# The down products of a MoE feed-forward layer: every chunk as three rounded and low parts, none as one plain f32 product

## The chip, the cores and the metric

One Trainium2 chip, eight cores. Each core computes two of the 16 sequences (128 tokens of 256 features) from start to end; the cores exchange nothing. The metric is the device time in microseconds of the slowest core.

## What is computed

Two decoder layers, each with a self-attention, a cross-attention and a feed-forward part, six parts in all (A to F below), each with a layer norm ahead of it and its result added to x. The change lies in the last part, F, a mixture of 16 experts of 176 hidden units with a shared one of 352. Cut to what matters:

```python
h1 = jnp.einsum('td,eid->tei', xt, W1)
h3 = jnp.einsum('td,eid->tei', xt, W3)
g = jax.nn.silu(h1) * h3 * combine[:, :, None]
y = jnp.einsum('tei,edi->td', g, W2)
z = jax.nn.silu(xt @ Ws1.T) * (xt @ Ws3.T) @ Ws2.T
return (y + z).reshape(shape)
```

All experts are computed for all tokens; `combine` is zero for those that a token does not use. Everything is f32. The products with W2 and Ws2 are the down products.

## The kernel before

**Precision.** A f32 value can go through TensorE plain, or as `fp32r`, a rounded form. Where the kernel uses the rounded form it writes an operand as a high part (the value copied to `fp32r`) and a low part (the value minus the high part), and a product as three: high x high, high x low and low x high. They are accumulated in PSUM like any other.

**Stage F.** The 3168 units (352 shared, 16 x 176) are cut into nine blocks of 352, b = 0 to 8, and for the down products into 25 chunks of 128 units. A chunk belongs to the block that ends it, so `CHUNKS_OF` is 2, 3, 3, 3, 2, 3, 3, 3, 3. The weights of a block lie in one SBUF piece `f{b}`: 1408 columns for h1 and h3, then 256 columns for each chunk of the down product. For each block:

1. ACT rounds the hidden weights to the high half of `f_parts`, h1 and h3 apart (`round_hidden`, 704 columns each), and VectorE subtracts to get the low half, in three parts of 704, 352 and 352 columns (`hidden_rest`, L372). For blocks 0 to 2 GpSimd does this, in stages D and E (`REST_ON_POOL`, L134). `f_parts` has three buffers.
2. TensorE makes h1 and h3 (`hidden_f`, L819), six products each of 352 columns. The hidden products of h1 need only the first part of the low half, those of h3 the other two.
3. ACT makes `f_silu` (L1153), VectorE multiplies to `f_g` in two halves (`gated`, L1579).
4. TensorE transposes `f_g` to PSUM, one transpose of 128 columns for each chunk (`transposes_f`, L847).
5. ACT copies the first chunk of the transposed result to `f_gT`, plain, and the other one or two to `f_g_hi` (`gated_hi`, L1138). VectorE subtracts to get `f_g_lo` of those others (`gated_lo`, L1618).
6. ACT rounds the down weights of those others to `w_hi` (`round_weights`, L908), GpSimd subtracts to get `w_lo`, one instruction of 256 columns for each chunk (`rest_of_weights`, L1192, L1197). `w_hi` and `w_lo` have three buffers of four chunks, filled in the order of the list `SPLITS` (L125), which has stage C's weights first, then D's, then F's; F's entry says how many chunks of a block are split.
7. TensorE makes the down product (`down_f`, L860) into `y`, the first 256 columns of PSUM bank 1: the first chunk plain, the others in three parts. With three chunks that is one plain product and six of `fp32r`.

**The order.** Every engine's order is written out by hand, with semaphores between them:

- TensorE, for b = 0 to 8: hidden h1 of b, down of b-3, transposes of b-2, hidden h3 of b; then transposes 7, down 6, transposes 8, down 7, down 8.
- VectorE: after the gate's small operations `gated(0)` and `gated(1)`, then for b = 2 to 8: low part 0 of block b+1, `gated(b-1)`, `gated_lo(b-2)`, low parts 1 and 2 of block b+1 (for b = 2, where `gated(1)` is already done, `gated_lo(0)` alone stands in the middle); at the end `gated(8)`, `gated_lo(7)`, `gated_lo(8)`.
- ACT: round h1 weights of b+2, `f_silu` of b, round h3 weights of b+2, `gated_hi(b-2)`, `round_weights` of b (from b = 3; the first three rounds stand in stage E).
- GpSimd: the low parts of the down weights of blocks 0 and 1 in stage E; then it waits for `comb` (L1615, the experts' factors) and does those of blocks 2 to 8, each when its `w_hi` is there.

The weights have landed long before; there is no load in the loop of stage F.

Of the kernel before, what the change touches and what calls it, by code (L numbers as in the profile page):

```python
# [15 lines left out]
F32R = mybir.dt.float32r  # L16
# [5 lines left out]
ALU = mybir.AluOpType  # L22
# [3 lines left out]
P = 128  # L26
B, S, D = 16, 64, 256
CORES = 8
NB = B // CORES
T = NB * S  # L30
# [10 lines left out]
BLOCKS_F = UNITS_F // WIDE_F  # L41
ENDS_F = [(b + 1) * WIDE_F // P if b < BLOCKS_F - 1 else CHUNKS_F for b in range(BLOCKS_F)]
CHUNKS_OF = [end - start for start, end in zip([0] + ENDS_F, ENDS_F)]
HIDDEN_F = 2 * KC * WIDE_F
# [43 lines left out]
class Narrow:  # L88
# [24 lines left out]
    def column(self, c):  # L113
# [9 lines left out]

WIDE_C = ("c_shared", "c_g0", "c_u0", "c_g1", "c_u1")
SPLITS = ([(name, GROUP, D, 0) for name in WIDE_C] + [(f"d{g}", GROUP, 1024, 768) for g in range(GROUPS_D)]  # L125
          + [(f"f{b}", CHUNKS_OF[b] - 1, D, 0) for b in range(BLOCKS_F)])
SPLIT_D = len(WIDE_C)
SPLIT_F = SPLIT_D + GROUPS_D
SPLIT_BUFS = 3
# [22 lines left out]
def decoder(nc, A, out):  # L152
    ctx = ExitStack()
    with ctx:
# [6 lines left out]
        ps = ctx.enter_context(nc.psum_tensor("ps", [P, 8, 512], F32))  # L161
# [26 lines left out]
        def ar(name, shape, dt=F32):  # L188
            return areas.enter_context(nc.sbuf_tensor(name, shape, dt))
# [37 lines left out]

        f_silu, f_g = ar("f_silu", [P, 2, WIDE_F]), ar("f_g", [P, CHUNKS_F * P])
        f_n_hi, f_n_lo = ar("f_n_hi", [P, KC, T], F32R), ar("f_n_lo", [P, KC, T], F32R)
        f_g_hi, f_g_lo = ar("f_g_hi", [P, 2, 2 * T], F32R), ar("f_g_lo", [P, 2, 2 * T], F32R)  # L230
        f_gT = ar("f_gT", [P, 2, T])
        g_score, g_mask, g_pick = ar("g_score", [P, E_MOE]), ar("g_mask", [P, E_MOE + 4]), ar("g_pick", [P, E_MOE])
        g_top, g_rank, g_cmp, g_eq = ar("g_top", [P, 4]), ar("g_rank", [P, 4]), ar("g_cmp", [P, 4, 4]), ar("g_eq", [P, 4, 4])
        g_top8, g_left = ar("g_top8", [P, 8]), ar("g_left", [P, E_MOE + 4])
# [45 lines left out]
        def w(name, lo, hi):  # L280
            reg, at, _ = PIECES[name]
            return region[reg][:, at + lo:at + hi]
# [4 lines left out]

        def split_src(n):
            name, chunks, step, first = SPLITS[n]
            at = HIDDEN_F + D if n >= SPLIT_F else 0  # L290
            return w(name, at, at + chunks * step).rearrange("p (c s) -> p c s", s=step)[:, :, first:first + D]

        def split_buffer(n, lasting, of_c):
# [5 lines left out]
        def split_hi(n):  # L299
            return split_buffer(n, w_hi, (g1_hi, c_w_hi))  # L300

        def split_lo(n):
            return split_buffer(n, w_lo, (g1_lo, c_w_lo))
# [9 lines left out]
        y = ps[:, 1, 0:D]  # L313
# [14 lines left out]
        def rests_done(n, c):  # L328

            return sum(chunks for _, chunks, _, _ in SPLITS[:n]) + c + 1  # L330
# [85 lines left out]
        def _(pe):  # L416
            def mm(o, lhsT, rhs, start, stop):
                return pe.matmul(o, lhsT, rhs, start=start, stop=stop, skip_group_check=True)  # L418
# [440 lines left out]

            def down_f(b):  # L860

                split = range(CHUNKS_OF[b] - 1)
                hi, lo = ([t[:, b % 2, i * T:(i + 1) * T] for i in split] for t in (f_g_hi, f_g_lo))
                pe.wait_ge(w_hi_done, SPLIT_F + b + 1)
                pe.wait_ge(f_ghi, b + 1)
                mm(y, f_gT[:, b % 2, :], w(f"f{b}", HIDDEN_F, HIDDEN_F + D), False, False)
                for i in split:
                    mm(y, hi[i], split_hi(SPLIT_F + b)[:, i, :], False, False)
                for i in split:
                    pe.wait_ge(w_lo_done, rests_done(SPLIT_F + b, i))  # L870
                    mm(y, hi[i], split_lo(SPLIT_F + b)[:, i, :], False, False)
                pe.wait_ge(f_glo, b + 1)
                for i in split:
                    final = b == BLOCKS_F - 1 and i == CHUNKS_OF[b] - 2
                    last = mm(y, lo[i], split_hi(SPLIT_F + b)[:, i, :], False, final)
                last.then_inc(y_full if final else f_down, 1)

            for b in range(BLOCKS_F):
                hidden_f(b, 0, 2, f_h1)
                if b == 0:  # L880
                    gate_f()
                if b >= 3:
                    down_f(b - 3)
                if b >= 2:
                    transposes_f(b - 2)
                hidden_f(b, 1, 4, f_h3)
            transposes_f(BLOCKS_F - 2)
            down_f(BLOCKS_F - 3)
            transposes_f(BLOCKS_F - 1)
            down_f(BLOCKS_F - 2)  # L890
            down_f(BLOCKS_F - 1)


        @block.scalar
        def _(act):
            def copy(dst, src):
                return act.activation(dst, src, ACT.Copy)  # L897
# [10 lines left out]
            def round_weights(n):  # L908

                act.wait_ge(*landing(SPLITS[n][0]))  # L910
                if n >= SPLIT_D:
                    act.wait_ge(*products_done(n - (SPLIT_D if n < SPLIT_D + SPLIT_BUFS else SPLIT_BUFS)))
                copy(split_hi(n), split_src(n)).then_inc(w_hi_done, 1)
# [224 lines left out]
            def gated_hi(b):  # L1138

                n = CHUNKS_OF[b] * T  # L1140
                act.wait_ge(f_tr, b + 1)
                if b >= 2:
                    act.wait_ge(f_down, b - 1)
                copy(f_gT[:, b % 2, :], ps[:, 6 + b % 2, 0:T])
                copy(f_g_hi[:, b % 2, 0:n - T], ps[:, 6 + b % 2, T:n]).then_inc(f_ghi, 1)

            for b in range(BLOCKS_F):
                if BUFS_F <= b + 2 < BLOCKS_F:
                    round_hidden(b + 2, 0)
                act.wait_ge(f_h1, b + 1)  # L1150
                if b >= 2:
                    act.wait_ge(f_gated, b - 1)
                act.activation(f_silu[:, b % 2, :], ps[:, 2 + b % 2, 0:WIDE_F], ACT.Silu, scale=rstd[:]).then_inc(f_silued, 1)  # L1153
                if BUFS_F <= b + 2 < BLOCKS_F:
                    round_hidden(b + 2, 1)
                if b >= 2:
                    gated_hi(b - 2)
                if b >= SPLIT_BUFS:
                    round_weights(SPLIT_F + b)
            gated_hi(BLOCKS_F - 2)  # L1160
            gated_hi(BLOCKS_F - 1)


        @block.gpsimd
        def _(pool):
# [26 lines left out]
            def rest_of_weights(n, chunks=None):  # L1192

                pool.wait_ge(w_hi_done, n + 1)

                for c in chunks or range(SPLITS[n][1]):
                    pool.tensor_tensor(split_lo(n)[:, c], split_src(n)[:, c], split_hi(n)[:, c], ALU.subtract).then_inc(w_lo_done, 1)  # L1197
                    pool.wait_ge(w_lo_done, rests_done(n, c))
# [60 lines left out]
        def _(ve):  # L1259
# [108 lines left out]
            for axis in range(2):  # L1368
                f = slice(4 * axis, 4 * axis + 4)
# [61 lines left out]
            for part in ET_ON_VE["b"]:  # L1431
                n, lo, hi = HB.parts[part]
# [185 lines left out]
            def gated_lo(b):  # L1618

                n = CHUNKS_OF[b] * T  # L1620
                ve.wait_ge(f_ghi, b + 1)
                ve.tensor_tensor(f_g_lo[:, b % 2, 0:n - T], ps[:, 6 + b % 2, T:n], f_g_hi[:, b % 2, 0:n - T], ALU.subtract).then_inc(f_glo, 1)  # L1622

            gated(1)
            for b in range(2, BLOCKS_F):
                if b + 1 < BLOCKS_F and not REST_ON_POOL[b + 1][0]:
                    hidden_rest(ve, b + 1, 0)
                if b == 2:
                    gated_lo(0)
                else:  # L1630
                    gated(b - 1)
                    gated_lo(b - 2)
                if b + 1 < BLOCKS_F:
                    for part in (1, 2):
                        if not REST_ON_POOL[b + 1][part]:
                            hidden_rest(ve, b + 1, part)
            gated(BLOCKS_F - 1)
            gated_lo(BLOCKS_F - 2)
            gated_lo(BLOCKS_F - 1)
            ve.wait_ge(y_full, 6)  # L1640
# [110 lines left out]
```

## Time and profile before

| what | us |
|---|---|
| median of three runs (lowest, highest) | 142.31 (142.24, 142.48) |
| the profiled execution | 142.32 |
| its span, first to last instruction, core 1, the slowest | 140.6 |
| spans of the eight cores | 139.6 to 140.6 |
| TensorE busy | 130.8 |
| VectorE busy | 94.6 |
| ACT busy | 78.3 |
| GpSimd busy | 60.8 |

Times in the profile count from the span's start. PE is TensorE's products, PEld its weight loads, DVE VectorE, POOL GpSimd. "x18" is a count of instructions, and the two numbers after it in a row of groups are busy time in us and the mean of one in ns, then the idle time of the engine ahead of them and what ended it. All products are recorded by one helper on line 418, transposes of stage F on line 857, and ACT's copies on line 897, so the names of the tiles tell them apart. A plain f32 product is two instructions in the trace (x2). Products are pipelined: the start of one to the start of the next says what it occupies, not its length.

### The profile page before, as it was taken

What the parts mean: (1) busy time and instruction counts of PE and PEld (TensorE: products, weight loads), DVE (VectorE), ACT (ScalarE), POOL (GpSimd) and SP (SyncE); (2) the same over time, 40 slices, a digit from 0 to 9 for tenths busy, and PEclk for the clock granted to TensorE, in tenths of its full rate; (3) what the DMA queues carried; (4) which work ended last, traced back from release to release, by engine and by line L of the source; (5) the groups of instructions that cost most, each with busy time, mean ns of one, the idle gap of its engine ahead of it and who ended that gap; (6) DMA issues with size and microseconds to landing.
All of it is one profiled execution on the core that took longest, in us unless ns stands there. A gap on an engine that the chain in (4) does not pass through costs nothing.

```text
span 140.6 us, 3084 instructions; the slowest of 8 cores (139.6 to 140.6 us)
## 1 busy us (share of the span) xinstructions
PE 130.8 (93%) x1128; PEld 108.5 (77%) x1128; DVE 94.6 (67%) x260; ACT 78.3 (56%) x156; POOL 60.8 (43%) x89
## 2 busy tenths in 40 slices
PE   6799897899989989999999999999799989999992
PEld 2176794677677569999999867998448979999891
DVE  0759769956678442768875864247825789999951
ACT  4078376788653274725126271356573999895430
POOL 4512088917990004696705300697041054244440
PEclk9999999999999999999999999999999999999999
DMA  4899999999999999999999999993000000000001
GB/s 78 235 250 282 350 321 259 297 300 311 317 338 331 329 330 321 333 305 328 319 338 329 327 339 317 334 320 141 0 0 5 0 0 0 2 0 0 5 0 37
DMA packets 6062, 29.61 MB, mean 211 GB/s; under 512 B 928, under 2 KB 1440, under 8 KB 4640
## 3 DMA queue, kind: packets, MB, share of 16 engines
q1 hardware_dynamic: 6048, 29.42, 66.2%
q8 instruction: 9, 0.15, 0.4%
q14 instruction: 5, 0.04, 0.1%
HBM read 29.29 MB, written 0.13 MB: 209 GB/s over the span
## 4 chain that ended last, share of the span: by engine, by line
PE 57%; DVE 24%; ACT 9%; issue 4%; DMA 2%; POOL 1%; ACTq 0%; POOLq 0%; DVEq 0%
PE ps L418 53%; DVE f_parts L372 9%; DMA x_sb<-in_x 2%; DVE smax L1321 2%; DVE e L1329 2%; DVE f_g L1592 2%; PE ps L454 2%; ACT f_parts L897 1%; POOL rstd L1180 1%; DVE f_g_lo L1622 1%; DVE stats L1276 1%; ACT e L953 1%; ACT L1153 1%; ACT L1047 1%; PE ps L781 1%
## 5 line engine op out<-in xcount | busy, mean ns | idle before, releaser
L1197 POOL TENSOR_TENSOR w_lo<-w_mid,w_hi 128x256 fp32r<-128x256 f32 x31 | 23.8, 769 | 33.2 <-ACT w_hi L897 27.3
L418 PE MATMUL ps<-nT,w_mid 128*128 128x128 f32 x192 | 23.2, 277 | 0.3 <-DVE nT L1316 0.3
L418 PEld LDWEIGHTS ps<-nT,w_mid 128*128 128x128 f32 x192 | 22.1, 192 | 0.7 <-issue 0.4
L418 PE MATMUL ps<-f_parts,f_n_hi 128*128 128x352 f32 x72 | 16.8, 335 | 0.7 <-DVE f_parts L372 0.5
L372 DVE TENSOR_TENSOR f_parts<-w_mid,f_parts 128x352 fp32r<-128x352 f32 (+1 forms) x18 | 13.8, 768 | 0.4
L1180 POOL TENSOR_TENSOR rstd<-var,minus_half 128x1 f32<-128x1 f32 x6 | 3.6, 592 | 22.3 <-DVE var L1278 22.3
L418 PEld LDWEIGHTS ps<-f_parts,f_n_hi 128*128 128x128 f32 x72 | 11.9, 188 | 1.1 <-DVE f_parts L372 0.8
L897 ACT ACTIVATE f_parts<-w_mid 128x704 fp32r<-128x704 f32 x16 | 12.6, 793 | 0.1
L418 PE MATMUL ps<-nT,w_low 128*128 128x128 f32 x88 | 11.0, 279 | 0.2 <-DVE nT L1316 0.2
L418 PEld LDWEIGHTS ps<-nT,w_low 128*128 128x128 f32 x88 | 10.3, 192 | 0.6 <-issue 0.5
L1197 POOL TENSOR_TENSOR w_lo<-w_low,w_hi 128x256 fp32r<-128x256 f32 x12 | 8.7, 728 | 3.9 <-ACT w_hi L897 3.1
L897 ACT ACTIVATE w_hi<-w_mid 128x512 fp32r<-128x512 f32 (+2 forms) x12 | 9.1, 758 | 0.0
L1066 ACT ACTIVATE ps<-ps 128x256 f32<-128x256 f32 x4 | 1.5, 368 | 13.3 <-DVE ps L1532 13.3
L418 PE MATMUL ps<-f_parts,f_n_lo 128*128 128x352 f32 x36 | 8.9, 326 | 0.0
L418 PE MATMUL ps<-busy 128*128 128x512 bf16 (+1 forms) x17 | 6.0, 461 | 1.7 <-DVE busy L1363 1.3
L1520 DVE COPY dk<-ps 128x512 f32<-128x512 f32 x4 | 2.8, 692 | 7.0 <-PE ps L418 7.0
L372 POOL TENSOR_TENSOR f_parts<-w_mid,f_parts 128x352 fp32r<-128x352 f32 (+1 forms) x6 | 7.1, 1182 | 0.6 <-ACT f_parts L897 0.3
L418 PEld LDWEIGHTS ps<-f_parts,f_n_lo 128*128 128x128 f32 x36 | 6.3, 188 | 0.2 <-DVE f_n_lo L1576 0.2
L1153 ACT ACTIVATE f_silu<-ps,rstd 128x352 f32<-128x352 f32 x9 | 5.0, 557 | 2.5 <-PE ps L418 1.5
L1592 DVE SCALAR_TENSOR_TENSOR f_g<-f_silu,comb,ps 128x176 f32<-128x176 f32 x16 | 5.6, 395 | 0.2
L1288 DVE TENSOR_REDUCE total<-ps 128x1 f32<-128x256 f32 x4 | 1.7, 425 | 6.1 <-PE ps L418 6.1
L418 PEld LDWEIGHTS ps<-busy 128*128 128x128 bf16 x17 | 1.7, 112 | 5.3 <-issue 1.5
(264 smaller groups left out, 318.0 us busy)
## 6 DMA issues: line engine op xcount, KB each, us to landing
w_mid<-in_w_d SPq DMA_DIRECT2D x4, 2048.0 KB, 27.2
w_mid<-in_w_f SPq DMA_DIRECT2D x7, 1088.0 KB, 15.9
w_low<-in_w_e_q SPq DMA_DIRECT2D x4, 512.0 KB, 19.0
w_low<-in_w_c_g SPq DMA_DIRECT2D x2, 512.0 KB, 13.9
w_low<-in_w_c_u SPq DMA_DIRECT2D x2, 512.0 KB, 15.3
w_mid<-in_w_e SPq DMA_DIRECT2D x2, 512.0 KB, 17.5
w_low<-in_w_e SPq DMA_DIRECT2D x2, 512.0 KB, 9.9
w_own<-in_w_f SPq DMA_DIRECT2D x1, 960.0 KB, 35.6
```

Of the source, the lines that this page charges most:

```text
L372: engine.tensor_tensor(f_lo(b, lo, hi), w(f"f{b}", lo, hi), f_hi(b, lo, hi), ALU.subtract).then_inc(done, 1)
L418: return pe.matmul(o, lhsT, rhs, start=start, stop=stop, skip_group_check=True)
L454: pe.transpose(ps[:, 7 * k, 0:P], normed[:, k * P:(k + 1) * P], ident[:]).then_inc(ln_tr, 1)
L897: return act.activation(dst, src, ACT.Copy)
L1153: act.activation(f_silu[:, b % 2, :], ps[:, 2 + b % 2, 0:WIDE_F], ACT.Silu, scale=rstd[:]).then_inc(f_silued, 1)
L1180: pool.tensor_tensor(rstd[:], var[:], minus_half[:], ALU.pow).then_inc(rstd_done, 1)
L1197: pool.tensor_tensor(split_lo(n)[:, c], split_src(n)[:, c], split_hi(n)[:, c], ALU.subtract).then_inc(w_lo_done, 1)
L1288: small(ve.tensor_reduce(total[:], src, AX_X, ALU.add))
L1321: small(ve.tensor_reduce(smax[:, n, :].rearrange("p (t v) -> p t v", t=s3.shape[1]), s3, AX_X, ALU.max))
L1329: ve.tensor_tensor(e[:, n, :].rearrange("p (t v k) -> p t v k", t=tiles, k=S)[:, t0:t1], s3[:, t0:t1], bcast(mx, [P, t1 - t0, heads, S]), ...
L1520: ve.tensor_copy(dk[:].rearrange("p h b k -> p (h b k)"), ps[:, 3, :]).then_inc(d_k_out, 1)
L1592: last = ve.scalar_tensor_tensor(out=f_g[:, at:at + HID_F], in0=f_silu[:, b % 2, units], scalar=comb[:, expert:expert + 1], in1=bank[:, un ...
```

## The change

The entry of `SPLITS` for F names all chunks of a block, and the source of the split starts at the first chunk. `f_gT` and its copy go; `f_g_hi` and `f_g_lo` hold three chunks instead of two. The plain product of each of the nine blocks is left out, and its chunk gets three `fp32r` products with the others.

```diff
--- before.py
+++ after.py
@@ -123,7 +123,7 @@
 
 WIDE_C = ("c_shared", "c_g0", "c_u0", "c_g1", "c_u1")
 SPLITS = ([(name, GROUP, D, 0) for name in WIDE_C] + [(f"d{g}", GROUP, 1024, 768) for g in range(GROUPS_D)]
-          + [(f"f{b}", CHUNKS_OF[b] - 1, D, 0) for b in range(BLOCKS_F)])
+          + [(f"f{b}", CHUNKS_OF[b], D, 0) for b in range(BLOCKS_F)])
 SPLIT_D = len(WIDE_C)
 SPLIT_F = SPLIT_D + GROUPS_D
 SPLIT_BUFS = 3
@@ -227,8 +227,7 @@
 
         f_silu, f_g = ar("f_silu", [P, 2, WIDE_F]), ar("f_g", [P, CHUNKS_F * P])
         f_n_hi, f_n_lo = ar("f_n_hi", [P, KC, T], F32R), ar("f_n_lo", [P, KC, T], F32R)
-        f_g_hi, f_g_lo = ar("f_g_hi", [P, 2, 2 * T], F32R), ar("f_g_lo", [P, 2, 2 * T], F32R)
-        f_gT = ar("f_gT", [P, 2, T])
+        f_g_hi, f_g_lo = ar("f_g_hi", [P, 2, 3 * T], F32R), ar("f_g_lo", [P, 2, 3 * T], F32R)
         g_score, g_mask, g_pick = ar("g_score", [P, E_MOE]), ar("g_mask", [P, E_MOE + 4]), ar("g_pick", [P, E_MOE])
         g_top, g_rank, g_cmp, g_eq = ar("g_top", [P, 4]), ar("g_rank", [P, 4]), ar("g_cmp", [P, 4, 4]), ar("g_eq", [P, 4, 4])
         g_top8, g_left = ar("g_top8", [P, 8]), ar("g_left", [P, E_MOE + 4])
@@ -287,7 +286,7 @@
 
         def split_src(n):
             name, chunks, step, first = SPLITS[n]
-            at = HIDDEN_F + D if n >= SPLIT_F else 0
+            at = HIDDEN_F if n >= SPLIT_F else 0
             return w(name, at, at + chunks * step).rearrange("p (c s) -> p c s", s=step)[:, :, first:first + D]
 
         def split_buffer(n, lasting, of_c):
@@ -859,11 +858,10 @@
 
             def down_f(b):
 
-                split = range(CHUNKS_OF[b] - 1)
+                split = range(CHUNKS_OF[b])
                 hi, lo = ([t[:, b % 2, i * T:(i + 1) * T] for i in split] for t in (f_g_hi, f_g_lo))
                 pe.wait_ge(w_hi_done, SPLIT_F + b + 1)
                 pe.wait_ge(f_ghi, b + 1)
-                mm(y, f_gT[:, b % 2, :], w(f"f{b}", HIDDEN_F, HIDDEN_F + D), False, False)
                 for i in split:
                     mm(y, hi[i], split_hi(SPLIT_F + b)[:, i, :], False, False)
                 for i in split:
@@ -871,7 +869,7 @@
                     mm(y, hi[i], split_lo(SPLIT_F + b)[:, i, :], False, False)
                 pe.wait_ge(f_glo, b + 1)
                 for i in split:
-                    final = b == BLOCKS_F - 1 and i == CHUNKS_OF[b] - 2
+                    final = b == BLOCKS_F - 1 and i == CHUNKS_OF[b] - 1
                     last = mm(y, lo[i], split_hi(SPLIT_F + b)[:, i, :], False, final)
                 last.then_inc(y_full if final else f_down, 1)
 
@@ -1141,8 +1139,7 @@
                 act.wait_ge(f_tr, b + 1)
                 if b >= 2:
                     act.wait_ge(f_down, b - 1)
-                copy(f_gT[:, b % 2, :], ps[:, 6 + b % 2, 0:T])
-                copy(f_g_hi[:, b % 2, 0:n - T], ps[:, 6 + b % 2, T:n]).then_inc(f_ghi, 1)
+                copy(f_g_hi[:, b % 2, 0:n], ps[:, 6 + b % 2, 0:n]).then_inc(f_ghi, 1)
 
             for b in range(BLOCKS_F):
                 if BUFS_F <= b + 2 < BLOCKS_F:
@@ -1619,7 +1616,7 @@
 
                 n = CHUNKS_OF[b] * T
                 ve.wait_ge(f_ghi, b + 1)
-                ve.tensor_tensor(f_g_lo[:, b % 2, 0:n - T], ps[:, 6 + b % 2, T:n], f_g_hi[:, b % 2, 0:n - T], ALU.subtract).then_inc(f_glo, 1)
+                ve.tensor_tensor(f_g_lo[:, b % 2, 0:n], ps[:, 6 + b % 2, 0:n], f_g_hi[:, b % 2, 0:n], ALU.subtract).then_inc(f_glo, 1)
 
             gated(1)
             for b in range(2, BLOCKS_F):
```

`CHUNKS_OF[b]` is 2 or 3, so a block's rounding of down weights goes from 256 or 512 columns to 512 or 768, its low parts from one or two instructions to two or three, and its `f_g_hi` and `f_g_lo` from 128 or 256 columns to 256 or 384.

## Rows read from the trace of the kernel before

**Rows 1.** the page of the profile, its first part

```profile
span 140.6 us, 3084 instructions; the slowest of 8 cores (139.6 to 140.6 us)
...
PE 130.8 (93%) x1128; PEld 108.5 (77%) x1128; DVE 94.6 (67%) x260; ACT 78.3 (56%) x156; POOL 60.8 (43%) x89
```

**Rows 2.** busy by stretch: PE, PEld, DVE, ACT, POOL, TensorE clock, DMA share, GB/s

```profile
100.00:105.00 5.00, 4.26 (x32) 2.26 (x32) 2.09 (x7) 3.70 (x8) 1.45 (x2) 1.00 0.00 0
115.00:130.00 15.00, 15.00 (x103) 14.77 (x102) 14.52 (x27) 12.26 (x28) 5.77 (x7) 1.00 0.00 1
```

**Rows 3.** the chain that ended last, 95 to 141 us, shares by line, then pieces

```profile
by line: DVE f_parts L372 27.6%; PE ps L418 23.3%; issue 8.8%; DVE f_g L1592 6.3%; ACT f_parts L897 4.4%; DVE f_g_lo L1622 3.5%; ACT L1153 2.8%; PE ps L781 2.6%; PE ps L857 1.9%; ACT f_silu L1153 1.2%; POOL rstd L1180 1.2%; PE ps L454 1.2%;
...
114.52 0.10 DVE f_g_lo L1622
...
133.64 0.55 PE ps L857 x3
```

**Rows 4.** timeline of TensorE (start us, us, instruction), 107 to 141 us

```profile
121.13 0.59 PE L418 MATMUL ps<-w_mid,f_gT 128*128 128x256 f32 x2
...
121.80 0.40 PE L418 MATMUL ps<-w_lo,f_g_hi 128*128 128x256 f32 x2
122.04 0.41 PE L418 MATMUL ps<-w_hi,f_g_lo 128*128 128x256 f32 x2
122.29 0.49 PE L857 MATMUL ps<-ident,f_g 128*128 128x128 f32 x3
...
133.64 0.55 PE L857 MATMUL ps<-ident,f_g 128*128 128x128 f32 x3 [0.19 <-DVE f_g L1592]
...
137.57 0.40 PE L418 MATMUL ps<-w_hi,f_g_lo 128*128 128x256 f32 x2
```

**Rows 5.** groups of instructions by form, 105 to 141 us

```profile
L372 DVE TENSOR_TENSOR f_parts<-w_mid,f_parts 128x352 fp32r<-128x352 f32 x12 | 8.5, 705 | 0.2
...
L1592 DVE SCALAR_TENSOR_TENSOR f_g<-f_silu,comb,ps 128x176 f32<-128x176 f32 x16 | 5.6, 395 | 0.2
...
L897 ACT ACTIVATE w_hi<-w_mid 128x512 fp32r<-128x512 f32 x5 | 3.2, 644 | 0.0
...
L1622 DVE TENSOR_TENSOR f_g_lo<-ps,f_g_hi 128x256 fp32r<-128x256 f32 x7 | 2.9, 420 | 1.3 <-ACT f_g_hi L897 1.3
...
L897 ACT ACTIVATE f_gT<-ps 128x128 f32<-128x128 f32 x9 | 2.5, 281 | 3.5 <-PE ps L857 3.4
...
L1622 DVE TENSOR_TENSOR f_g_lo<-ps,f_g_hi 128x128 fp32r<-128x128 f32 x2 | 0.6, 287 | 0.4 <-ACT f_g_hi L897 0.4
...
L897 ACT ACTIVATE w_hi<-w_mid 128x256 fp32r<-128x256 f32 x1 | 0.4, 421 | 0.0
```

**Rows 6.** timeline of ACT at the end of stage E

```profile
102.94 0.62 ACT L897 ACTIVATE w_hi<-w_mid 128x512 fp32r<-128x512 f32 x1
...
106.03 0.28 ACT L897 ACTIVATE f_n_hi<-ps 128x128 fp32r<-128x128 f32 x1 [0.96 <-PE ps L454]
```

**Rows 7.** timeline of GpSimd, 98 to 141 us

```profile
102.32 1.53 POOL L1197 TENSOR_TENSOR w_lo<-w_mid,w_hi 128x256 fp32r<-128x256 f32 x2 [4.38 <-ACT w_hi L897]
107.69 0.55 POOL L1180 TENSOR_TENSOR rstd<-var,minus_half 128x1 f32<-128x1 f32 x1 [3.85 <-DVE var L1278]
...
112.66 2.08 POOL L1197 TENSOR_TENSOR w_lo<-w_mid,w_hi 128x256 fp32r<-128x256 f32 x2 [4.34 <-DVE comb L1615]
...
120.39 0.74 POOL L1197 TENSOR_TENSOR w_lo<-w_mid,w_hi 128x256 fp32r<-128x256 f32 x1 [1.34 <-ACT w_hi L897]
...
127.21 1.82 POOL L1197 TENSOR_TENSOR w_lo<-w_mid,w_hi 128x256 fp32r<-128x256 f32 x2 [1.46 <-ACT w_hi L897]
...
133.74 1.54 POOL L1197 TENSOR_TENSOR w_lo<-w_mid,w_hi 128x256 fp32r<-128x256 f32 x2 [1.84 <-ACT w_hi L897]
```

**Rows 8.** timeline of VectorE, beside GpSimd's work for block 6

```profile
127.92 0.52 DVE L372 TENSOR_TENSOR f_parts<-w_mid,f_parts 128x352 fp32r<-128x352 f32 x1
...
128.47 0.94 DVE L372 TENSOR_TENSOR f_parts<-w_mid,f_parts 128x352 fp32r<-128x352 f32 x1
```

## The prediction

> **What bounds the kernel now.** I read the busy shares first [rows 1]: TensorE 93% of a 140.6 us span, VectorE 67%, GpSimd 43%. They are a mean over six stages, and the change lies in the last one (F, from about 105 us), so the stretches come next [rows 2]. Between 115 and 130 us TensorE and VectorE are both full, TensorE for all of the 15 us and VectorE for 14.5. The share can't say which of them sets the pace. The chain of waits can [rows 3]: over the last 46 us it puts 27.6% on VectorE's f_parts subtraction (L372), 6.3% and 3.5% on its f_g and f_g_lo, and 23.3% on products, two thirds of these before stage F. From 114.52 to 133.6 us every piece of it is VectorE work. At 133.64 the chain passes to TensorE: the transposes of block 7 start after 0.19 us of idle time, released by f_g [rows 4]; all names of blocks follow the code's b, 0 to 8. From there TensorE runs without a wait to the last product at 137.57. So the stage has two saturated engines, and where the last VectorE dependency falls VectorE is the later one, by 0.2 us. A delay of VectorE before 133.6 goes to the end one for one; TensorE's time before that point is worth nothing, and its time after it is worth all.
>
> **TensorE, nine blocks.** The down product of a three-chunk block is one plain f32 product and six of rounded or low parts: it starts at 121.13 and the next transposes at 122.29, 1.16 us. Two rounded products start 0.24 us apart from the next two (121.80, 122.04), so 0.12 each; 1.16 - 6 x 0.12 = 0.44 for the plain one [rows 4]. Three rounded ones in its place take 0.36: a gain of 0.08 per block, 0.7 over nine. Only the down products of blocks 6, 7 and 8 lie behind 133.64, so 3 x 0.08 = **-0.2 us** reaches the end; the other six only make TensorE wait earlier.
>
> **VectorE, the low part of g.** Each f_g_lo subtraction gets 128 more columns. The form of 256 takes 420 ns and that of 128 takes 287 [rows 5], so +0.13 us each. Six of the nine (blocks 0 to 5) stand in VectorE's order ahead of f_g of block 7, which releases TensorE: 6 x 0.13 = **+0.8 us** on the path. The seventh lies between f_g(7) and f_g(8), and block 8's f_g is needed 1.5 us later than block 7's (one transposition and one down product), so it and the last two are covered by down(6) and down(7).
>
> **ACT.** The copy of f_gT (281 ns, nine times) goes and f_g_hi becomes wider by as many columns: one instruction less. The rounding of a block's weights grows by 256 columns, 421 to 644 ns between the forms of 256 and 512, +0.22 us per block [rows 5]. ACT waits 3.4 us in all for transposes in front of those copies, in six of the blocks, which covers this from block 3 on; in effect GpSimd starts each block at most 0.2 us later. The roundings of blocks 0, 1 and 2 sit in stage E. Behind the last of them (102.94 us) ACT still waits 0.96 us before 106.03 [rows 6]. Cost taken: none. If that cover were gone it would be 0.2 us.
>
> **GpSimd.** One more 128x256 subtraction per block, 0.74 us plus 0.07 to the next. Blocks 0 and 1 fall in stage E; GpSimd has idled 4.38 us before 102.32 and idles 3.85 before 107.69 [rows 7], so 0.8 us more fits twice. It costs nothing itself. In blocks 2 to 8 GpSimd is also idle between blocks (1.34 to 4.34 us), and the low weights of a block wait long for their products: the nearest case is block 8, begun at 133.74 [rows 7], whose three parts (3 x 0.81) would be there at 136.2, while its products of low weights run just before the last group at 137.57 [rows 4]. So GpSimd is never what TensorE waits for.
>
> **The two together, the term that matters.** VectorE's f_parts subtraction of 352 columns takes 0.52 us at 127.92 and 0.94 at 128.47, the same form on the same sources [rows 8]. The difference is GpSimd: its two subtractions of block 6 start at 127.21 and run to 129.0. The 12 such subtractions have a mean of 705 ns [rows 5], so contention already costs 12 x (0.705 - 0.52) = 2.2 us. Eleven GpSimd subtractions (two for each of blocks 2, 3, 5, 6 and 7, one for block 4) cause it: 0.20 us each. In blocks that show it, the 11 shrink to 8 (3, 5, 6 and 7), at 0.28 each; block 2 started beside a 704-column subtraction and was itself the one delayed (2.08 us for two [rows 7]), and block 4's single one at 120.39 ran beside f_g, which reads PSUM, and cost nothing. The one row of a full hit gives 0.42. The change adds six GpSimd subtractions before f_g(7) (blocks 2 to 7; block 8's come after it, at 133.74, beside PSUM work). Bounds: zero each, as at 120.39, and 0.42 each, 2.5 us. Zero for all is hard: VectorE has about 1.1 us of PSUM work per block (f_g of two halves, 5.6 us over eight blocks, 0.7 less the overlap of the halves; f_g_lo 0.55 for 384 columns, 0.46 to the next), three GpSimd subtractions last 2.4. Walking the blocks forward with the new lengths I get a hit in block 2 (the third one now starts at about 114.8, beside the first 352-column subtraction), small additions in 3, 4 and 5 and larger ones in 6 and 7. I take 0.24, between 0.20 and 0.28: 6 x 0.24 = **+1.4 us**.
>
> The rule behind this is in the Trainium skill, SBUF — State Buffer, "Who interferes with whom": a VectorE instruction with two SBUF inputs and a GpSimd one that reads SBUF take the shared port in turn, and the second blocks until the first is done. By that rule a hit could cost up to a whole GpSimd subtraction, which with the row's 0.74 us would make the term 4.4 us; the rows agree with a block, but at 128.47 with only 0.42 us of it.
>
> **Sum.** +0.8 + 1.4 - 0.2 = +2.0. The profiled execution took 142.32 us around its span of 140.6, 0.01 above the median of 142.31; 142.3 + 2.0 = 144.3. The first f_g_lo waits for ACT, whose merged copy should be ready a little sooner, so I say **144.2**.
>
> **Rivals.**
> A, forecast: VectorE sets the end; widened f_g_lo and more contention. 70%.
> B, TensorE is the bound after all. For it: 15.00 of 15 us busy between 115 and 130, only 0.2 us of idle at the joint. The stage would give the whole 0.7: 141.6, faster. Point of decision: f_g(7) would have to be done by about 133.4 with the longer VectorE chain; before the change it is done at 133.60 already, so VectorE would need to lose contention worth over 1 us. This could happen only if the later start of GpSimd put its work under f_g and f_g_lo. 5%.
> C, the added GpSimd work meets no f_parts subtraction, or as much is saved by the shift as added: only the wider f_g_lo remains, 142.3 + 0.8 - 0.2 = 142.9. 9%. With part of B's shift, the end lies within 0.2% of before: 4%.
> D, every added GpSimd subtraction is a full hit of 0.42: 142.3 + 0.8 + 2.5 - 0.2 = 145.4. If GpSimd then starts while VectorE takes the long form of 704, both its parts wait in turn and it grows further; with 0.74 each it is 147.3. 12%.
> E, TensorE's clock falls because it waits more. The granted clock is 1.00 in 100 to 105 us, with TensorE busy 4.26 of 5 [rows 2]; the new idle time of about 2 us in 20 leaves it at 4.5 of 5. No sign of it; it would add to A, and is inside D's chance.
>
> **Numbers.** The range holds A with its bounds 0.10 to 0.38 per hit and reaches to C below and D above: 142.9 to 145.4. A measurement of this kernel can tell about 0.2% (0.3 us) from no change. Faster than that: B, 5%. Within: 6% (4% and a part of C). Slower: 89%.
>
> **What would show it.** VectorE's f_g_lo at 0.55 us for 384 columns; the mean of the 352-column f_parts subtraction at about 0.82 instead of 0.705, and some of 704 columns above 0.9; TensorE with waits on VectorE f_parts inside 115 to 133 us, where it now has none; f_g(7) done near 135.8; from the transposes of block 7 to the end 4.0 us instead of 4.2. I am wrong if the 352-column mean stays at 0.7, if TensorE still shows no wait there, or if the stage before 105 us moves.

## The result, and the profile after

| | before | after |
|---|---|---|
| median, all runs beside each other | 142.47 us | 144.31 us |
| profiled execution | 142.32 us | 144.30 us |
| its span | 140.6 us | 142.5 us |

The ratio is 1.0116 (95% interval 1.008 to 1.0152): the change makes the kernel slower, by 1.65 us as that ratio has it. One of the executions of the kernel before took 144.0 us, the other undisturbed ones 142.2 to 142.6; it pulls the ratio down and widens its interval, and the medians differ by 1.84 us. The forecast was 144.2 us. In some executions of every kernel here a part of the cores is granted a lower TensorE clock (0.83 to 0.86 instead of 1.00); ratios are of executions without that, and all stretches are of cores at 1.00.

The first part of the page and the busy times of the same stretch as in [rows 2] (PE, PEld, DVE, ACT, POOL busy us, TensorE clock, DMA share, GB/s):

```profile
span 142.5 us, 3102 instructions; the slowest of 8 cores (141.4 to 142.5 us)
PE 131.4 (92%) x1137; PEld 108.6 (76%) x1137; DVE 97.4 (68%) x260; ACT 79.8 (56%) x147; POOL 69.2 (49%) x98
```

```profile
115.00:130.00 15.00, 14.58 (x98) 13.29 (x97) 14.58 (x25) 12.02 (x21) 9.91 (x11) 1.00 0.01 2
```

TensorE was busy for all of the 15 us and now misses 0.4; its weight loads went from 14.77 to 13.29 us; VectorE is as full as before; GpSimd went from 5.77 to 9.91 us. The clock stays at 1.00. Two TensorE waits on VectorE tell where:

```profile
128.67 0.59 PE L417 MATMUL ps<-f_parts,f_n_hi 128*128 128x352 f32 x2 [0.26 <-DVE f_parts L371]
...
135.85 0.55 PE L856 MATMUL ps<-ident,f_g 128*128 128x128 f32 x3 [0.32 <-DVE f_g L1589]
```

The first is new; the second is the joint that stood at 133.64 with 0.19 us [rows 4]. The groups by form, 105 to 143 us, which answer to [rows 5]:

```profile
L371 DVE TENSOR_TENSOR f_parts<-w_mid,f_parts 128x352 fp32r<-128x352 f32 x12 | 9.4, 783 | 0.2
...
L371 DVE TENSOR_TENSOR f_parts<-w_mid,f_parts 128x704 fp32r<-128x704 f32 x6 | 5.8, 966 | 0.2
...
L1619 DVE TENSOR_TENSOR f_g_lo<-ps,f_g_hi 128x384 fp32r<-128x384 f32 x7 | 3.9, 552 | 0.9 <-ACT f_g_hi L895 0.8
```

In the kernel before, the form of 704 columns was:

```profile
L372 DVE TENSOR_TENSOR f_parts<-w_mid,f_parts 128x704 fp32r<-128x704 f32 x6 | 5.4, 896 | 0.2
```

And two pieces of the chain that ended last (start us, length us):

```profile
115.45 0.95 DVE f_parts L371
...
127.29 1.33 DVE f_parts L371
```

The first is the second 352-column subtraction of VectorE's iteration b = 2, 0.54 before; the other is a 704-column one, 0.90 before. Both run beside a third GpSimd subtraction that was not there.

To compare executions I take stage F from a fixed point, the start of VectorE's `total` reduction of its layer norm, to two others: the start of the two halves of f_g(7), which release TensorE, and the copy of x at the end. "f_parts" is the sum of VectorE's two f_parts groups. The values (us) are of the slowest core of the profiled execution; its eight cores agree within about 0.1 us.

| kernel | to f_g(7) | to the end | f_parts | ratio of times, interval |
|---|---|---|---|---|
| before | 28.34 | 33.46 | 13.8 | 1 |
| after | 30.44 | 35.32 | 15.2 | 1.0116 (1.008 to 1.0152) |
| glo_wide | 28.65 | 33.77 | 13.2 | 1.0033 (1.0016 to 1.0051) |
| weights_more | 30.05 | 35.15 | 15.5 | 1.0124 (1.0106 to 1.0142) |
| products_only | 27.98 | 32.85 | 13.5 | 0.9958 (0.9944 to 0.9971) |
| early2 | 30.07 | 34.96 | 14.8 | 1.0107 (1.0089 to 1.0124) |
| before_nolow | 26.60 | 33.06 | 11.6 | 0.998 (0.9971 to 0.9989) |
| after_nolow | 26.88 | 32.39 | 11.6 | 0.9928 (0.9889 to 0.9967) |
| tail3 | 29.05 | 33.94 | 14.5 | 1.0034 (1.0021 to 1.0047) |
| mix | 28.37 | 33.25 | 14.1 | 0.9983 (0.9974 to 0.9993) |

Before to after: f_g(7) 2.10 us later; behind it 33.46 - 28.34 = 5.12 became 35.32 - 30.44 = 4.88, so 0.24 given back. That is +1.86, all in stage F.

### The profile page after: what moved, and what is told of

Read it like the earlier page. It is cut to its first block, busy times and chain, and to the rows that moved or that the text cites. A ratio compares the mean times of both kernels' runs of the same rounds, so it can differ in the third digit from the quotient of the medians.

```text
span 142.5 us, 3102 instructions; the slowest of 8 cores (141.4 to 142.5 us)
## 1 busy us (share of the span) xinstructions
PE 131.4 (92%) x1137; PEld 108.6 (76%) x1137; DVE 97.4 (68%) x260; ACT 79.8 (56%) x147; POOL 69.2 (49%) x98
## 4 chain that ended last, share of the span: by engine, by line
PE 55%; DVE 22%; ACT 8%; DMA 6%; issue 5%; SPq 1%; POOL 1%; POOLq 0%; ACTq 0%; DVEq 0%
PE ps L417 51%; DVE f_parts L371 10%; DMA w_low<-in_w_b_kv 6%; DVE f_g L1589 2%; DVE f_g_lo L1619 2%; DVE e L1326 1%; DVE smax L1318 1%; POOL rstd L1177 1%; PE ps L453 1%; SPq L381 1%; PE ps L508 1%; ACT f_parts L895 1%; ACT L1150 1%; ACT L1045 1%; ACT eT L895 1%
## 5 line engine op out<-in xcount | busy, mean ns | idle before, releaser
L1194 POOL TENSOR_TENSOR w_lo<-w_mid,w_hi 128x256 fp32r<-128x256 f32 x39 | 31.5, 807 | 29.0 <-ACT w_hi L895 22.4
L417 PE MATMUL ps<-f_parts,f_n_hi 128*128 128x352 f32 x72 | 17.9, 345 | 1.1 <-DVE f_parts L371 0.7
L371 DVE TENSOR_TENSOR f_parts<-w_mid,f_parts 128x352 fp32r<-128x352 f32 (+1 forms) x18 | 15.2, 844 | 0.4
L895 ACT ACTIVATE w_hi<-w_mid 128x768 fp32r<-128x768 f32 (+2 forms) x12 | 10.7, 894 | 0.0
L895 ACT ACTIVATE f_g_hi<-ps 128x384 fp32r<-128x384 f32 (+1 forms) x9 | 4.2, 469 | 3.5 <-PE ps L856 3.4
```

The source lines that it names most:

```text
L371: engine.tensor_tensor(f_lo(b, lo, hi), w(f"f{b}", lo, hi), f_hi(b, lo, hi), ALU.subtract).then_inc(done, 1)
```

## The experiments

Theory V: VectorE sets the end of stage F, through the wider f_g_lo and through GpSimd's subtractions beside its own. Rival T: TensorE sets the pace. The edits are shown in part, with "..." where lines are left out.

### One third of the change at a time

**glo_wide**: only the wider high and low parts of g.

```diff
...
-                copy(f_g_hi[:, b % 2, 0:n - T], ps[:, 6 + b % 2, T:n]).then_inc(f_ghi, 1)
+                copy(f_g_hi[:, b % 2, 0:n], ps[:, 6 + b % 2, 0:n]).then_inc(f_ghi, 1)
...
-                ve.tensor_tensor(f_g_lo[:, b % 2, 0:n - T], ps[:, 6 + b % 2, T:n], f_g_hi[:, b % 2, 0:n - T], ALU.subtract)
+                ve.tensor_tensor(f_g_lo[:, b % 2, 0:n], ps[:, 6 + b % 2, 0:n], f_g_hi[:, b % 2, 0:n], ALU.subtract)
```

Left out are the wider buffers and the product's reading them from the second chunk on.

> The kernel before, with f_g_hi and f_g_lo as wide as in the changed kernel (the extra chunk is not used, the plain product stays). Theory V (VectorE sets the end of stage F): the six widened subtractions ahead of f_g of block 7 cost 0.13 us each, so f_g(7) ends 0.8 us later and the time rises by 0.8 us (ratio 1.0056). Theory T (TensorE sets the pace): TensorE's work is unchanged, so no change (ratio 1.000).

Measured 1.0033: slower, so T falls here, but by 0.5 us and not 0.8 (f_g(7) is 0.31 us later). The trace has both terms:

```profile
L372 DVE TENSOR_TENSOR f_parts<-w_mid,f_parts 128x352 fp32r<-128x352 f32 x12 | 7.9, 654 | 0.2
```

The six wider instructions are there (552 ns for 384 columns), and at the same time the f_parts subtractions lost 0.6 us of their contention: with f_g_lo longer, VectorE comes to its f_parts work later while GpSimd starts at the same time. In block 5 GpSimd starts at 124.14 and VectorE's f_parts work at 124.77, against 124.03 and 124.34 before. So more of GpSimd's instruction is over when VectorE's begins.

**weights_more**: only the rounding and low parts of all down weights.

```diff
-          + [(f"f{b}", CHUNKS_OF[b] - 1, D, 0) for b in range(BLOCKS_F)])
+          + [(f"f{b}", CHUNKS_OF[b], D, 0) for b in range(BLOCKS_F)])
...
-                    mm(y, hi[i], split_hi(SPLIT_F + b)[:, i, :], False, False)
+                    mm(y, hi[i], split_hi(SPLIT_F + b)[:, i + 1, :], False, False)
...
```

Left out are the source of the split, which starts at the first chunk, and the same step to i + 1 in the other products.

> The kernel before, with the down weights of all chunks rounded and their low parts made on GpSimd, as in the changed kernel (the extra parts are not used, the plain product stays). Theory V with contention: six more GpSimd subtractions ahead of f_g(7) cost VectorE's f_parts subtractions about 1.4 us in all (bounds 0 and 2.5), ratio 1.010; the mean of the 352-column form rises from 705 ns to about 800. Theory T: no change in the time as long as the low weights are there in time.

Measured 1.0124, 1.8 us, as much as the whole change. VectorE executes the same instructions with the same shapes as before, and takes 1.7 us longer for them:

```profile
L372 DVE TENSOR_TENSOR f_parts<-w_mid,f_parts 128x352 fp32r<-128x352 f32 x12 | 9.3, 776 | 0.2
...
L372 DVE TENSOR_TENSOR f_parts<-w_mid,f_parts 128x704 fp32r<-128x704 f32 x6 | 6.2, 1036 | 0.2
```

Half of it is in the 704-column form (896 to 1036 ns), which I had priced at nothing.

**products_only**: only TensorE's products.

```diff
-                mm(y, f_gT[:, b % 2, :], w(f"f{b}", HIDDEN_F, HIDDEN_F + D), False, False)
+                for _ in range(3):
+                    mm(y, hi[0], split_hi(SPLIT_F + b)[:, 0, :], False, False)
```

> The kernel before, with three rounded products in place of each plain one, on operands that are there anyway (so the first chunk's contribution is left out and the second's high part is added thrice more); no other engine does anything more. Theory V: only the three down products behind f_g(7) count, -0.2 us (ratio 0.998). Theory T: all nine count, -0.7 us (ratio 0.995).

Measured 0.9958, 0.6 us faster. That is the size that T gives and outside what V gave (0.998), but T's cause is not there. The chain still reaches TensorE through f_g(7), after 0.18 us of idle time at 133.08. Behind f_g(7) the end is 0.25 us nearer (4.87 against 5.12), as V says. The other 0.36 us is f_g(7) itself coming earlier, on VectorE, whose f_parts group is 0.4 us shorter:

```profile
L372 DVE TENSOR_TENSOR f_parts<-w_mid,f_parts 128x352 fp32r<-128x352 f32 x12 | 8.1, 674 | 0.2
```

A faster TensorE transposes earlier, so ACT rounds earlier and GpSimd starts earlier against VectorE. For block 5, counted from the fixed point, the transposes (those of block 3) and GpSimd's start are both 0.24 us earlier while VectorE's f_parts work starts at the same time. As many subtractions meet, but less of GpSimd's is left: the 352-column one beside block 5 takes 0.58 us instead of 0.81, the one beside block 7 0.84 instead of 0.96.

The three parts do not add up to the change. In the profiled executions they give 0.31 + 1.69 - 0.61 = 1.39 us against 1.86. The ratios seem to (+0.33 + 1.24 - 0.42 = +1.15%, the change 1.16%), but the interval of the last is 0.8 to 1.5%, so this shows nothing. Each part changes the phase of the others.

### The hit of block 2, taken out

**early2**: the changed kernel with this in GpSimd's order, and its loop starting at block 3.

```diff
+            rest_of_weights(SPLIT_F + 2)
             rstd_of(5)
```

> The changed kernel, with GpSimd's low parts of block 2's down weights made in its idle time ahead of the last norm instead of beside VectorE's first f_parts subtractions. Theory V with contention: the hit at 115.45 us (0.95 instead of 0.52 us) goes, so 0.4 us less than the changed kernel, about +1.2 over the kernel before (ratio 1.009). If instead the added cost is not from GpSimd's subtractions meeting VectorE's, the time stays that of the changed kernel (1.012).

f_g(7) is 0.37 us earlier than in the changed kernel and the end 0.36; the 352-column subtraction after 115 us takes 0.54 again instead of 0.95, and around each later block the sum of the f_parts subtractions is what it was within 0.03 us. By the times alone 1.0107 and 1.0116 can't be told apart. By the traces they can: the stretch to the end is 34.93 to 34.98 us on the eight cores, against 35.31 to 35.37 in the changed kernel.

### Contention taken out altogether

**before_nolow**, **after_nolow**: no GpSimd subtractions for blocks 2 to 8, in either kernel; TensorE reads what the low buffers hold.

```diff
-            for b in range(2, BLOCKS_F):
-                rest_of_weights(SPLIT_F + b)
...
-                    pe.wait_ge(w_lo_done, rests_done(SPLIT_F + b, i))
+                    pe.wait_ge(w_lo_done, rests_done(SPLIT_F + b, i) if b < 2 else rests_done(SPLIT_F + 1, SPLITS[SPLIT_F + 1][1] - 1))
```

> The kernel before without GpSimd's subtractions for blocks 2 to 8 (their products of low weights read what the buffers hold already, so the low part of those weights is left out; TensorE's work is the same). Theory V: VectorE's f_parts subtractions lose all contention (352 columns in 0.53 us, 2.2 us in all), f_g(7) is done near 131.5, and TensorE becomes the bound: it had only 0.2 us of idle time at the joint, so only 0.2 to 0.3 us is gained, ratio 0.998. Theory T (TensorE was the bound all along): no change, 1.000. If VectorE alone counted: -2.2 us, 0.985.

> The changed kernel without GpSimd's subtractions for blocks 2 to 8 (their low part is left out). Theory V: without contention the wider f_g_lo still leaves VectorE ahead of TensorE (f_g(7) near 132.3), so now the shorter products of all blocks count and the changed form is the faster one: 0.7 us less than the kernel before without these subtractions, ratio to the kernel before 0.993 to 0.994. If the wider f_g_lo by itself were enough to make the changed kernel slower, this would be at 1.002 or above.

Measured 0.998 and 0.9928. In before_nolow each f_parts subtraction is at its bare length:

```profile
L372 DVE TENSOR_TENSOR f_parts<-w_mid,f_parts 128x352 fp32r<-128x352 f32 x12 | 6.3, 521 | 0.2
...
L372 DVE TENSOR_TENSOR f_parts<-w_mid,f_parts 128x704 fp32r<-128x704 f32 x6 | 5.3, 891 | 0.2
```

VectorE gains 2.2 us, f_g(7) starts 1.74 us earlier, and the end moves by only 0.4. The chain of after_nolow says why, TensorE alone from 114 us on:

```profile
114.03 1.30 PE ps L417 x8
115.33 0.33 PE ps L856 x3
115.66 3.02 PE ps L417 x21
...
134.60 2.15 PE ps L417 x18
```

Here the changed form beats the old one by 0.67 us of stretch (33.06 - 32.39), nine times 0.07, with the wider f_g_lo still in it. So the products are cheaper, as the change means them to be, and it is GpSimd's subtractions that turn the sign.

**glo_wide_nolow**: glo_wide without those subtractions.

> The run with the wider f_g_hi and f_g_lo alone, now without GpSimd's subtractions for blocks 2 to 8 (their low part is left out). Theory V: TensorE is the bound there and VectorE has about 1.8 us to spare at f_g(7), so the wider subtractions cost nothing: the same as the kernel before without those subtractions, ratio 0.998. Rival (the wider subtractions delay TensorE by themselves, through f_g_lo being late for the down product): 1.000 or more.

There is no ratio for this kernel. On the six cores whose clock is 1.00 the stretch to the end is 33.07 to 33.16 us, beside 32.98 to 33.06 on the cores of before_nolow, with f_g(7) 0.45 us later: once TensorE is the bound, the wider f_g_lo costs 0.1 us at most, against 0.3 in glo_wide. V said nothing at all.

### Towards a faster version

**tail3**, **mix**: a list says how many chunks of each block stay plain.

```diff
+PLAIN_F = [1, 1, 1, 1, 1, 1, 0, 0, 0]    (tail3)
+PLAIN_F = [1, 1, 1, 2, 1, 2, 0, 0, 0]    (mix)
...
-          + [(f"f{b}", CHUNKS_OF[b] - 1, D, 0) for b in range(BLOCKS_F)])
+          + [(f"f{b}", CHUNKS_OF[b] - PLAIN_F[b], D, 0) for b in range(BLOCKS_F)])
...
```

> The change in blocks 6, 7 and 8 alone (the ones whose down products lie behind f_g(7)); blocks 0 to 5 keep the plain product. Theory V: -0.24 us from the three products behind the joint, f_g_lo wider only where it is covered, but GpSimd gets one more subtraction in blocks 6 and 7 ahead of f_g(7): up to 0.42 each. Expected +0.1 to +0.5 us against the kernel before, ratio 1.001 to 1.004. If the contention depended on the place alone (GpSimd's third one falling beside PSUM work in block 7): -0.2, 0.998.

> As the run with the change in blocks 6, 7 and 8 alone, and in blocks 3 and 5 two plain chunks and one split one instead of one and two: TensorE +0.08 us for each, VectorE -0.13 each and one GpSimd subtraction less beside its f_parts work in each. Theory V: VectorE gains 0.3 to 0.8 us before f_g(7) against that run, TensorE's own pace then limits the joint to at most 0.2 us earlier than in the kernel before; with -0.24 behind it the total is 0 to -0.4 us against the kernel before, ratio 0.997 to 1.000. If contention is not what delays VectorE, it stays where the run with blocks 6 to 8 is.

tail3 is at 1.0034. Its part behind f_g(7) is 4.89 us, 0.23 less than before; f_g(7) is 0.71 us later with no wider f_g_lo ahead of it, since GpSimd has one subtraction more in blocks 6 and 7. mix is at 0.9983 (0.9974 to 0.9993), a complete version that beats the kernel before, by 0.25 us: more plain products in the middle, where they spare VectorE and GpSimd, and three-part ones at the end, where only TensorE counts. Its chain alternates:

```profile
129.11 0.98 PE ps L419 x6
130.09 0.03 DVE f_g L1596
...
131.87 0.96 DVE f_parts L373
...
133.62 0.55 PE ps L858 x3
```

TensorE sets it to 130 us and VectorE from there to the joint.

**mix78** (`[1, 1, 1, 2, 1, 2, 1, 0, 0]`) and **mix5** (`[1, 1, 1, 1, 1, 2, 1, 0, 0]`):

> Three products for every chunk in blocks 7 and 8 only, two plain chunks in blocks 3 and 5, one plain chunk in all others. Against the run that had blocks 6 to 8 in three products, VectorE has one GpSimd subtraction less beside it before f_g(7), so TensorE alone sets the joint (at most 0.2 us earlier than in the kernel before), and one product behind it is 0.08 us longer: -0.3 to -0.4 us against the kernel before, ratio 0.997 to 0.998. If VectorE were no longer near the bound there, it would be 0.08 us slower than that run.

> As the run with blocks 7 and 8 in three products and two plain chunks in 3 and 5, but block 3 has one plain chunk again: TensorE is 0.08 us shorter before the joint, VectorE gets 0.13 us and one GpSimd subtraction more. Theory V: VectorE binds the joint again and the time is the same as that run or up to 0.3 us more, ratio 0.998 to 1.000.

**mix78b**, the same kernel as mix78:

> The same kernel as the run with three products in blocks 7 and 8 and two plain chunks in 3 and 5, taken again because the chip was disturbed in nearly all runs of that call. Expected as there: ratio 0.997 to 0.998 against the kernel before, span of an undisturbed core 0.3 to 0.5 us under that of the kernel before.

None of these has a ratio; what can be compared is cores whose clock is 1.00. In the profiled executions the stretch to the end is 33.11 to 33.15 us on the four such cores of mix78 and 33.03 to 33.10 on the four of mix5, against 33.36 to 33.46 on the cores of before and 33.15 to 33.25 on those of mix. The mean span of such cores, over all executions, lies under that of the kernel before beside them by 0.24 us for mix78 (20 cores), 0.36 for mix78b (12 cores), 0.27 for mix5 (16 cores) and 0.22 for mix (82 cores), with a standard error near 0.1 for the first three. One execution of mix5 had all its cores at 1.00 and took 142.04 us, against 142.21 for the one of the kernel before beside it. So both look faster than the kernel before. Whether mix78 or mix5 beats mix stays open.

## Why the prediction was right, and where a step was not

- **The bound.** Right. VectorE's delay passes to the end at the joint: f_g(7) 2.10 us later, end 1.86 later, the difference being the tail.
- **Tail of TensorE, -0.2.** 0.24, and 0.25 in products_only and 0.23 in tail3.
- **"TensorE's time before that point is worth nothing."** This step failed. products_only made f_g(7) 0.36 us earlier though it changed nothing on VectorE. TensorE's pace sets when ACT and GpSimd start, and through that how much of GpSimd's instruction is left when VectorE's begins. In the changed kernel this gain is contained in the contention that was measured, so the sum did not show it.
- **Wider f_g_lo, +0.8.** Its length was right (552 ns for 384 columns, six ahead of the joint). Alone it cost 0.5 us in time, 0.3 in the profiled execution, because 0.6 us of contention went away with it. As a term by itself it was oversized.
- **Contention, +1.4.** f_parts went from 13.8 to 15.2 us, +1.4 for six subtractions. The share of the forms was not as forecast: 352 columns at 783 ns, not 820, and the 704-column form took 0.4 us that I had only named. Nor was the place. The hit beside block 2 came as forecast (+0.41 us), but beside blocks 3 to 7 the sums (two 352-column subtractions and the 704-column one behind them) grew by 0.29, 0.15, 0.13, 0.28 and 0.11, where I had small additions in 3, 4 and 5 and larger ones in 6 and 7. Alone the term is larger (1.7 us), and the other two parts of the change take some of it back. Sized one by one, as the experiments have them, f_g_lo was too high and contention too low; their sum, 2.2, is what the changed kernel shows (2.10). That a mean of 0.24 per subtraction came out so closely is in part luck, as the next point shows.
- **The price of one hit.** I read the 0.42 us of [rows 8] as a full hit and as only a part of a block. That was misread: it is a full block by an instruction that was already under way. The first two pairs below, from the changed kernel and from glo_wide, are a GpSimd subtraction and the VectorE one that begins while it runs; the last line, from the kernel before, is the GpSimd subtraction beside the 0.94 us of [rows 8]:

```profile
122.03 0.73 POOL L1194 TENSOR_TENSOR w_lo<-w_mid,w_hi 128x256 fp32r<-128x256 f32 x1
122.49 0.66 DVE L371 TENSOR_TENSOR f_parts<-w_mid,f_parts 128x352 fp32r<-128x352 f32 x1
...
128.14 0.74 POOL L1197 TENSOR_TENSOR w_lo<-w_mid,w_hi 128x256 fp32r<-128x256 f32 x1
128.18 1.08 DVE L372 TENSOR_TENSOR f_parts<-w_mid,f_parts 128x352 fp32r<-128x352 f32 x1
...
128.03 1.00 POOL L1197 TENSOR_TENSOR w_lo<-w_mid,w_hi 128x256 fp32r<-128x256 f32 x1
```

When VectorE's begins, 0.27, 0.70 and 0.56 us of GpSimd's are left; VectorE's takes 0.14, 0.56 and 0.42 us more than its bare 0.52. The wait is what is left, less 0.14 us, and nothing where less than that is left. This holds within 0.01 us for all 704 f_parts subtractions that begin beside a running GpSimd one, in both forms, over the ten kernels with such work (72 cores at a clock of 1.00); the 592 others have their bare length. So a hit costs anything from 0 to 0.56 us, by its moment, and neither D's 0.42 for every hit nor its 0.74 is a price of one.
- **ACT, GpSimd in stage E, clock: nothing.** Right. The stage F stretch starts at 104.65 us against 104.54, other kernels of both kinds at 104.17 to 104.51; the clock is 1.00.
- **Rival B** has its condition (VectorE without contention) made true in after_nolow, and there the change gains 0.67 us, as B had 0.7.
- **The block rule** of the Trainium skill, SBUF — State Buffer, "Who interferes with whom". The rows: VectorE's 352-column subtraction takes 0.52 us alone and up to 1.02 beside GpSimd in the changed kernel (1.08 in glo_wide), the 704-column one 0.89 and up to 1.32. f_g and the 256-column f_g_lo, which have one input in PSUM, take 394 and 420 ns whatever GpSimd does. By that rule an instruction with two SBUF inputs waits until GpSimd's is done and one with a single SBUF input does not; the trace agrees, but for the 0.14 us above. The longest wait, 0.56 us, is of a subtraction that began 0.04 us after GpSimd's.

## What to carry to other kernels

When a form of product is cheaper on the busiest engine but needs operands prepared by others, price the preparation on the engine that releases that one at its last wait, and price it together with what else that work makes that engine wait for. Where two engines are both full, a form can differ by place: the cheap product goes where only TensorE is left (the tail), the one that needs no helpers where they are the late ones. Three parts of a change tested alone may not add up if an overlap in time is what they cost.

## What had not been expected

That 0.42 to 0.43 us appears so often looks like a fixed price, and is not one. The waiting is mutual: at 128.03 us in the kernel before GpSimd's instruction begins while VectorE's of 127.92 still runs, waits too, and takes 1.00 us instead of 0.74. VectorE's next one begins as soon as the one ahead of it ends, and finds 0.56 us of GpSimd's left. Where one f_parts subtraction follows the next like this, and GpSimd's began during the first, the second waits 0.41 to 0.44 us in all 304 cases, with 352 columns or 704; in the other 400 it waits anything from 0 to 0.56 us. The sum therefore depends on the phase of a chain of three other engines: adding 0.8 us of VectorE work took 0.6 us of it away, and taking 0.7 us from TensorE took away 0.4.
